# Splitting 12 of 32 expert-weight pieces in the edge stage, not in the dispatch stage

**Trace summary.** The page is one execution under the profiler, slowest core; times in us unless marked ns, Lnnn a source line. Parts: engine busy times, 40 slices in busy tenths (PEclk is TensorE's granted clock), DMA queues, the critical chain, the costliest instruction groups (busy, mean ns, idle before and its releaser), DMA issues. The chain is left out here.

```text
span 2104.2 us, 32909 instructions
## 1 busy us (share of the span) xinstructions
PE 1721.3 (82%) x9918; PEld 1373.4 (65%) x9919; DVE 1188.4 (56%) x2702; ACT 798.4 (38%) x1588; POOL 1220.5 (58%) x1145
## 2 busy tenths in 40 slices
PE   4467777777768998999998796615999999999996
PEld 3355555555555666766665676614888888888885
DVE  7455555555554666666665576697545454444443
ACT  5133333333323433433333674320444444444443
POOL 1777777777777777777774002492344444545443
PEclk8688888888879999999999996657999999999998
DMA  8666666666667676776673577680132222223232
GB/s 290 208 212 226 218 217 209 217 219 217 220 205 231 225 231 200 249 230 225 223 230 122 190 250 215 227 266 13 35 50 43 48 43 47 46 45 48 43 50 32
DMA packets 136432, 342.59 MB, mean 163 GB/s; under 512 B 31306, under 2 KB 77545, under 8 KB 122395
## 3 DMA queue, kind: packets, MB, share of 16 engines
q0 software_dynamic: 66240, 156.59, 27.9%
q1 hardware_dynamic: 63852, 184.93, 25.7%
q10 hardware_dynamic: 6255, 0.10, 0.2%
HBM read 290.54 MB, written 51.00 MB: 162 GB/s over the span
## 5 line engine op out<-in xcount | busy, mean ns | idle before, releaser
L215 POOL DMA_INDIRECT gathered<-xn_rows,src_table x832 | 826.9, 994 | 261.2 <-issue 252.7
L943 PE MATMUL bank<-edge_attr,dst_select 128*128 128x256 f32 x1664 | 477.8, 452 | 188.4 <-DVE node_sum L739 139.1
L943 PEld LDWEIGHTS bank<-edge_attr,dst_select 128*128 128x128 f32 x1664 | 374.2, 230 | 290.8 <-ACT edge_attr L838 140.8
L727 DVE TENSOR_TENSOR edge_attr<-gathered,edge_attr 128x512 f32<-128x512 f32 x416 | 261.2, 690 | 428.4 <-DMA gathered<-xn_rows,src_table 424.4
L838 ACT ACTIVATE edge_attr<-edge_attr 128x2048 f32<-128x2048 f32 x104 | 198.7, 1910 | 680.7 <-DVE edge_attr L727 680.7
L1947 PE MATMUL bank<-rowsT_parts,expert_weights 128*128 128x256 f16 x3498 | 401.2, 273 | 10.0 <-issue 6.2
L1947 PEld LDWEIGHTS bank<-rowsT_parts,expert_weights 128*128 x3498 | 339.8, 98 | 58.1 <-issue 18.0
L1908 POOL DMA_INDIRECT out<-expert_out,output_row_of_slot x106 | 180.3, 1701 | 295.9 <-ACTq L2006 250.1
L2053 DVE SCALAR_TENSOR_TENSOR gated<-bank,silu 128x512 f32<-128x512 f32 x212 | 118.5, 559 | 180.0 <-ACT silu L1992 168.7
L1960 PE MATMUL bank<-expert_weights,gated_parts 128*128 x1802 | 205.4, 273 | 0.3 <-DVE gated_parts L2061 0.3
L1960 PEld LDWEIGHTS bank<-expert_weights,gated_parts 128*128 128x128 f16 x1802 | 176.2, 98 | 21.0 <-issue 0.5
(11 more groups left out here) (298 smaller groups left out, 2103.7 us busy)
## 6 DMA issues: line engine op xcount, KB each, us to landing
edge_attr<-in_edge_attr SPq DMA_DIRECT2D x104, 1024.0 KB, 5.4
gathered<-xn_rows,src_table POOLq DMA_INDIRECT x832
raw_weights<-in_L_ffn_w SPq DMA_DIRECT2D x20, 544.0 KB, 4.7
expert_weight_parts<-weight_parts SPq DMA_DIRECT2D x20, 544.0 KB, 3.1
expert_weights<-expert_weight_parts SPq DMA_DIRECT2D x5, 2176.0 KB, 10.7
late_raw_weights<-in_L_ffn_w SPq DMA_DIRECT2D x12, 544.0 KB, 5.9
rows_in<-xn_rows SPq DMA_DIRECT2D x16, 384.0 KB
rows_in<-in_x SPq DMA_DIRECT2D x16, 384.0 KB
```

Of the source, the lines that this page charges most:

```text
L215: pool.indirect_dma_start(out=rows[:, e, :], out_offset=None, in_=k.xn_d[:, :], in_offset=bass.IndirectOffsetOnAxis(ap=k.src[:, b, e:e + 1 ...
L727: last = dve.tensor_tensor(ea[:, e:e + ADDED, :], ga[:, e:e + ADDED, :], ea[:, e:e + ADDED, :], ALU.add)
L943: last = pe.matmul(WINP[j % 2][:, 0:C], SEL[j % 3][:, e, :], EA[j % 3][:, e, :], start=e == 0, stop=e == EK - 1)
```

**Old kernel.**

| what | us |
|---|---|
| median of three runs | 2102.78 |
| profiled execution, its own time / its span | 2105.91 / 2104.2 |
| busy in the span: TensorE, GpSimd, VectorE, ScalarE | 1721.3, 1220.5, 1188.4, 798.4 |
| one batch of the edge stage near 400 us, add to add | 10.26 |
| dispatch stage, first weight load issued to VectorE's last instruction | 1354.90 to 1461.22 |
| in it: VectorE's first slot column | 1401.29 |
| in it: one high part on ScalarE (128 x 1,088), median | 1.11 |
| in it: one low part on GpSimd, its two instructions, medians | 2.96 + 2.33 |

**Task.**

```python
xn = layernorm(x)
msg = relu(xn[src] + edge_attr)                      # 106,250 x 256
agg = zeros_like(xn).at[dst].add(msg)
h = relu(batch_norm((xn + agg) @ W1 + b1)) @ W2 + b2 # then a graph norm, relu, + xn
x = x + gnn(h) + mix(xn)                             # mix: a linear attention over all nodes
flat = layernorm(x)
probs = softmax(flat @ router_w.T); top 2, renormalised to gates
y_e = (silu(flat @ w1[e].T) * (flat @ w3[e].T)) @ w2[e].T
x = x + sum over the two chosen experts of gate * y_e
```

**Modification.** Pieces 20 to 31 are split in the edge stage, as 24 half pieces of 128 x 544, one in every second batch from batch 4 on. In batch b SyncE loads the raw half piece into the space of `hidden_stats`, which isn't used yet; in batch b + 1 ScalarE makes the high part, in b + 2 VectorE the low part, and SyncE stores both to DRAM. The dispatch stage no longer splits anything; it loads all eight experts' parts from DRAM.

```diff
+LATE = 20
+HALF = PC // 2
+HALVES = 2 * (PIECES - LATE)
...
+    RAWH = k.hst[:, :, :, :].rearrange("p f i s -> p (f i s)")[:, 0:HALF]
+    PARTSH = sb("weight_half_parts", [128, 2, HALF], F16, st)
+    half_turn = lambda m: 4 + 2 * m
...
         @block.sync          # edge stage
+            def half_store(m):
+                n, at = LATE * 2 + m, (LATE * 2 + m) % 8 * HALF
+                sp.wait_ge(parth_lo, m + 1)
+                sp.dma_start(k.w_d[:, n // 8, :, at:at + HALF], PARTSH[:, :, :]).then_inc(parth_out, 16)
+            def half_load(m):
+                n, at = LATE * 2 + m, (LATE * 2 + m) % 4 * HALF
+                sp.dma_start(RAWH, A["L0_ffn_w"][n // 4, :, at:at + HALF]).then_inc(rawh_in, 16)
...
             for b in range(NB):
                 if b + 2 < NB:
                     load(b + 2)
+                for m in range(HALVES + 1):
+                    if b == half_turn(m):
+                        if m > 0:
+                            half_store(m - 1)
+                        if m < HALVES:
+                            half_load(m)
...
         # VectorE, ahead of add(b) when b == half_turn(m) + 2
+            def half_low(m):
+                dve.wait_ge(parth_hi, m + 1)
+                dve.scalar_tensor_tensor(PARTSH[:, 1, :], RAWH, SW, PARTSH[:, 0, :], ALU.mult, ALU.subtract).then_inc(parth_lo, 1)
...
         # ScalarE, late in batch b == half_turn(m) + 1
+            def half_high(m):
+                act.wait_ge(rawh_in, 16 * (m + 1))
+                if m > 0:
+                    act.wait_ge(parth_out, 16 * m)
+                act.activation(PARTSH[:, 0, :], RAWH, ACT.Copy, scale=SW).then_inc(parth_hi, 1)
...
         @block.sync          # dispatch stage
-            for i, n in enumerate(LATE):
-                if i >= NRAW:
-                    sp.wait_ge(wt_lo, i - NRAW + 1)
-                at = n % 2 * PC
-                sp.dma_start(RAW[i % NRAW][:, :], A["L0_ffn_w"][n // 2, :, at:at + PC]).then_inc(raw_in[i % NRAW], 16)
-                if i % 2 == 1 and i // 2 < FROM_DRAM:
-                    sp.dma_start(W[:, i // 2, :, :], k.w_d[:, i // 2, :, :]).then_inc(w_in, 16)
-            sp.wait_ge(w_in, 16 * FROM_DRAM)
+            for e in range(NX):
+                sp.dma_start(W[:, e, :, :], k.w_d[:, e, :, :]).then_inc(w_in, 16)
+            sp.wait_ge(w_in, 16 * NX)
...
         @block.gpsimd        # dispatch stage
-            for i, n in enumerate(LATE):
-                e, at = n // 4, n % 4 * PC
-                pool.wait_ge(wt_hi, i + 1)
-                pool.tensor_scalar(RAW[i % NRAW][:, :], RAW[i % NRAW][:, :], SW, None, ALU.mult)
-                pool.drain()
-                pool.tensor_tensor(W[:, e, 1, at:at + PC], RAW[i % NRAW][:, :], W[:, e, 0, at:at + PC], ALU.subtract).then_inc(wt_lo, 1)
...
         @block.scalar        # dispatch stage
-                act.activation(W[:, e, 0, at:at + PC], RAW[i % NRAW][:, :], ACT.Copy, scale=SW).then_inc(wt_hi, 1)
```

More of the change, by code:

```diff
@@ L52 @@
 NPAIR = -(-N // PAIR)
-FROM_DRAM = 5
+LATE = 20
+HALF = PC // 2
+HALVES = 2 * (PIECES - LATE)
 ROW = C + 4
@@ L611, in edge_mix_stage @@
     xs_done = sem("node_rowsT_copied")
+    RAWH = k.hst[:, :, :, :].rearrange("p f i s -> p (f i s)")[:, 0:HALF]
+    PARTSH = sb("weight_half_parts", [128, 2, HALF], F16, st)
+    rawh_in, parth_hi, parth_lo, parth_out = (sem(n) for n in ("raw_half_in", "half_high", "half_low", "half_parts_out"))
+    half_turn = lambda m: 4 + 2 * m
     w1_in, ut_full, uc_done, up_full, h_used = (sem(n) for n in (
@@ L705, in _ @@
                     store(g)
+            sp.wait_ge(parth_out, 16 * HALVES)
         @block.gpsimd
@@ L809, in seen @@
                     dve.bn_stats(k.hst[:, 2 * j + f, p, :], k.HT[j][:, p, f, 0:w])
+            def half_low(m):
+                dve.wait_ge(parth_hi, m + 1)
+                dve.scalar_tensor_tensor(PARTSH[:, 1, :], RAWH, SW, PARTSH[:, 0, :], ALU.mult, ALU.subtract).then_inc(parth_lo, 1)
             select(0)
             for b in range(NB):
+                for m in range(HALVES):
+                    if b == half_turn(m) + 2:
+                        half_low(m)
                 add(b)
@@ L921, in _ @@
                     act.activation(knorm[:, :], NRM[:, C:C + CB], ACT.Sqrt).then_inc(norm_std, 1)
+                for m in range(HALVES):
+                    if b == half_turn(m) + 1:
+                        half_high(m)
                 n = b - TURN_PAIR
@@ L1236, in gnn_mlp_stage @@
     TURNS = range(0, NC - 2)
-    HERE = FROM_DRAM * (WL // PC)
+    HERE = LATE
     def pieces_at(c):
@@ L1621, in dispatch_stage @@
     slot, slot_empty = T("token_of_slot", [128, SLOTS]), T("slot_empty", [128, SLOTS])
[L1622 to L1627, removed]
     w_in = sem("expert_weights_in")
@@ L1658, in _ @@
                                pattern=[[1, TR]], channel_multiplier=-1).then_inc(ready, 1)
-            for i, n in enumerate(LATE):
-                e, at = n // 4, n % 4 * PC
-                pool.wait_ge(wt_hi, i + 1)
-                pool.tensor_scalar(RAW[i % NRAW][:, :], RAW[i % NRAW][:, :], SW, None, ALU.mult)
-                pool.drain()
-                pool.tensor_tensor(W[:, e, 1, at:at + PC], RAW[i % NRAW][:, :], W[:, e, 0, at:at + PC], ALU.subtract).then_inc(wt_lo, 1)
         @block.scalar
         def _(act):
-            def high(i, n):
-                e, at = n // 4, n % 4 * PC
-                act.wait_ge(raw_in[i % NRAW], 16 * (i // NRAW + 1))
-                act.activation(W[:, e, 0, at:at + PC], RAW[i % NRAW][:, :], ACT.Copy, scale=SW).then_inc(wt_hi, 1)
             act.wait_ge(shifted, 1)
             act.activation(prob[:, :, :], prob[:, :, :], ACT.Exp).then_inc(exped, 1)
-            for i in range(EARLY_HIGH):
-                high(i, LATE[i])
             with nc.allow_non_contiguous_dma("four words of each token"):
@@ L1680, in _ @@
                 act.dma_start(k.tok_d.rearrange("(t p) c -> p t c", p=TR)[:, :, C:ROW], extra[:, :, :]).then_inc(extra_out, 16)
-            for i in range(EARLY_HIGH, len(LATE)):
-                high(i, LATE[i])
             act.wait_ge(extra_out, 16)
```

**Effect.** The kernel now needs 1.6% less time.

The change makes the kernel faster: 2065.69 us (median of four runs, 2064.5 to 2075.95) against 2103.22 us before (four runs, one more than above). The ratio is 0.9835 with a 95% interval of 0.9816 to 0.9853, or 35 us (31 to 39); the two medians lie 37.5 us apart, inside that interval.

What follows compares the result with a forecast made beforehand. GpSimd's gather issues were taken to pace the edge stage's first half and VectorE to end the dispatch stage last; 2102.8 - 36 + 2 gave about 2069 us, range 2060 to 2081.

Steps and rivals of the forecast that it cites:

- VectorE's stretched instructions: Dispatch stage: without GpSimd's work, about 3.4 us back per group, 16 us, plus some 20 us before 1401.3 us; 36 us.
- the weights would land ahead of the new end: Dispatch stage: 17.8 MB of weights need 54 us, landing near 1410 us, ahead of the new end near 1425 us.
- The 331 GB/s: Load rate at the dispatch stage's start, at which the 17.8 MB of weights were forecast to need 54 us.
- VectorE waiting for selection matmuls: Dispatch stage: at TensorE's lower clock, selection matmuls may hold VectorE back by a microsecond or two.
- The added edge work: Edge stage: half-piece conversions, about 0.6 us ScalarE and 0.7 us VectorE per two batches, fit into waits; charged 0 to 3 us.
- The rival forecast: Edge stage: extra 13.4 MB delay gathers, taking 62 us at 217 GB/s; kernel some 2129 us; chance of slower 0.03.
- the forecast's 36 less 2 us: Whole kernel: 36 us gained in the dispatch stage, 2 us added back, from 2102.8 to about 2069 us.

**Why the prediction was right, and where it was not.**

**The main cause.** The kernel was forecast at 2069 us and took 2065.69 us. The gain is that of the dispatch stage, which fell from 106.3 to 71.3 us, because GpSimd's splitting of weights no longer holds VectorE up, and VectorE's chain is what ends that stage. Leaving out GpSimd's arithmetic alone, with nothing moved to the edge stage, gave a stage of 70.7 us and 2069.29 us against 2103.88; putting arithmetic of the same forms and sizes back into the changed kernel, on tiles that nobody reads, gave a stage of 106.1 us and 2108.16 us. VectorE never waited on a semaphore for this work. What it lost was inside its own instructions.

**Where VectorE's time goes.** The forecast added up VectorE's stretched instructions: 16 us in the slot columns and 20 us ahead of them. Measured are 16.1 and 18.8 us. The second is net of a wait of 1.44 us for TensorE's counts of tokens by expert, which shows in the changed kernel only, as VectorE now gets there sooner. The Trainium skill (SBUF — State Buffer, section "Who interferes with whom") explains it by a pair of memory ports that VectorE and GpSimd share under an exclusive lock, and says that ScalarE never waits there. The runs agree as to who is hurt: in the kernel before, one slot column took up to 2.257 us beside a subtraction on GpSimd and 1.02 to 1.28 us beside the beginning or the end of a scaling, where none takes over 0.342 us in the changed kernel, while ScalarE's twelve conversions of a piece took 1.109 to 1.110 us all along. They don't agree that the loser is held for the whole of the other's instruction, as that section of the Trainium skill has it: with only GpSimd's scalings put back, three VectorE instructions passed at 0.17 us each in the middle of a scaling of 2.96 us, and one of them had taken 2.07 us beside a subtraction in the kernel before.

**The loads.** That the weights would land ahead of the new end was right, and the rate forecast for them was too low. The 331 GB/s came from a stretch in which the loads of raw pieces waited for the splitting of earlier ones; with GpSimd's arithmetic left out, the same loads ran at 386 GB/s there. Queued at once in the changed kernel, the loads of the finished parts ran at 387 and 430 GB/s, and from 1392 us, 30 us before the end of the stage, only 64 GB/s were still moving.

**TensorE.** A microsecond or two of VectorE waiting for selection matmuls was forecast. It waited 0.59 us there, as long as in the kernel before, so this part of the forecast cost nothing new.

**The edge stage, the step that missed.** The added edge work was priced at 0 to 3 us, by the room of the engines, on the ground that GpSimd never waits for a buffer and keeps its pace. The engines did have room, and their two conversions (0.64 and 0.72 us) fitted. But the pace itself gave way while the half pieces moved: from batch 4 to batch 52 the batches fell 3.4 to 5.7 us behind the kernel before in five kernels with the whole edge work, and 4.1 us when only the 24 loads and 24 stores were added, without conversions, but 0.7 us when the edge stage was left alone. Added to the kernel before, the edge work alone costs 3.6 us (0.6 to 6.5); this reaches into the range that was forecast, but the reason for the range doesn't hold. The rival forecast, that the transfers would set the pace and cost 62 us, did not come about: alone they cost 3.8 us (0.2 to 7.6).

**The sum.** 35.0 us less in the dispatch stage and 3.6 us more in the edge stage make 31 us, at the lower end of the measured 35 us (31 to 39). Of the forecast's 36 less 2 us, the first came out a microsecond smaller, and the second was 1.6 us too small if the edge work costs as much in the changed kernel as alone. That stays open. With GpSimd's arithmetic left out and no edge work, the ratio is 0.9837, and with the change it is 0.9835, so these two show no price of the edge work, though each is known only to about 4 us. In the profile of the changed kernel the lag of 3.4 us at batch 52 is gone by the last batch, but from batch 52 on the profiles scatter over 8 us where the code is the same. One of the changed kernel's four runs took 2075.95 us and the others 2064.5 to 2065.78 us. That the forecast of 2069 us came within 4 us of the median is therefore in part luck: the single terms are not known that well.

**What to carry to other kernels.**

When an engine that never waits ends a stage last, compare the greatest duration of one of its instructions with the median: 2.257 against 0.339 us showed where the gain lay, though no wait in the profile named GpSimd. Side work on GpSimd next to a chain of small VectorE instructions can cost time though both engines show as merely busy; the same work taken away gave 35 us back. When work is moved into a stage paced by transfer issues, price its transfers as well as its engine time: here 13.4 MB of them alone cost 3.8 us (0.2 to 7.6), where the engines had room.

**What the runs showed of the hardware.**

- GpSimd's two forms harm VectorE differently: twelve subtractions of two inputs (2.24 to 2.39 us each) lengthened the stage by 18.6 us, twelve scalings by a constant (2.96 to 3.29 us each), though longer, by only 10.1 us, and VectorE gets through in their middle; together, alternating, they lengthened it by 34.8 us.
- Which VectorE instruction is held depends on its form too, as far as the profile's spans of GpSimd, which are rough, tell. Beside subtractions a VectorE reduction of 400 elements took its usual 0.57 us, while operations on two tiles took up to 2.46 us. In the last 0.8 us of a scaling an operation on two tiles passed at its usual 0.58 us; a copy that began 1.0 us before the end of another was held for 1.07 us.
- A gather on GpSimd takes 0.95 us, but about one in each batch takes more, up to 1.5 us. What the gathers between 120 and 600 us took beyond 0.95 us each, added up over those above 1.0 us, is 12.6 us in the kernel before, 12.4 us with GpSimd's split left out, 16.0 us after the change, and 16.2 us with the 24 loads and 24 stores of the edge work alone. These 3.4 and 3.6 us are about the size of the lag at batch 52, and they arise without any wait that the trace names. All 832 gathers of the kernel together, though, take 826.9 us before, 824.9 us after the change and 829.8 us with the added transfers alone. Through what the added transfers lengthen a gather wasn't shown.
- Eight loads of 2,176 KB queued together moved 430 GB/s over 25 us on this one core, at a DMA share of 1.01.
